# Storing the residual rows to the output early and adding the experts' results with an accumulating scatter

## The edit

x1 is stored from `rows` to the output group by group, after VectorE has written it and ahead of its normalisation in place, which waits until the store has landed. The stores go out on SyncE's queue, each ahead of the next group's load. The sorted row in DRAM becomes four words (token number, two zeros, probability) instead of 260. The experts' stage no longer reads or rebuilds x1: ScalarE writes probability times product, and GpSimd scatters it to the output with an addition done by the DMA, without an addition of its own. The ring of these products is eight tiles deep instead of four. The load of the hidden layer's weights (`fw1_parts`) and the writes of padding rows stand on SyncE behind the last store of x1.

```diff
--- before.py
+++ after.py
@@ -185,7 +185,7 @@
         m.wd_dram = nc.dram_tensor("wd_dram", [WDITEMS, P, 2 * 512], F16, kind="Internal").ap()
         m.table_dram = nc.dram_tensor("table_dram", [NP_, 2 * C], F16, kind="Internal").ap()
         m.adj_dram = nc.dram_tensor("adj_dram", [NADJ, P, P, NT], F16, kind="Internal").ap()
-        m.sorted_rows = nc.dram_tensor("sorted_rows", [(NEXP + 1) * REG, RW], F32, kind="Internal").ap()
+        m.sorted_tags = nc.dram_tensor("sorted_tags", [(NEXP + 1) * REG, TAGS], F32, kind="Internal").ap()
         m.sorted_h = nc.dram_tensor("sorted_h", [NEXP * REG + P, HID], F32, kind="Internal").ap()
         m.s_chain, m.chained = m.sem("chain"), 0
         args = Names()
@@ -1708,6 +1708,7 @@
     done = [-(-(t0 + k) // 2) for t0, k in groups]
     gw = m.gw
     m.s_normed = S("g_normed")
+    s_stored = [S(f"g_stored{q}") for q in range(RG)]
     assert take.next <= m.work + 6144
     def sync(sp):
         def load(q):
@@ -1719,14 +1720,26 @@
                 sp.dma_start(xr[:LAST, at, :], a.x[t0 * P:N, :]).then_inc(s_in[q % RG], 16)
             sp.dma_start(xnr[:, at:at + k, :], m.xn_dram[t0 * P:(t0 + k) * P, :].rearrange("(t p) c -> p t c", p=P)).then_inc(s_in[q % RG], 16)
 
+        def store(q):
+            t0, k = groups[q]
+            sp.wait_ge(s_x1, done[q])
+            if q >= RG:
+                sp.wait_ge(s_stored[q % RG], 16 * (q // RG))
+            if t0 + k < NT:
+                sp.dma_start(a.out[t0 * P:(t0 + k) * P, :].rearrange("(t p) c -> p t c", p=P), m.rows[:, t0:t0 + k, 0:C]).then_inc(s_stored[q % RG], 16)
+            else:
+                sp.dma_start(a.out[t0 * P:N, :], m.rows[:LAST, t0, 0:C]).then_inc(s_stored[q % RG], 16)
+
         for q in range(RG):
             load(q)
         for q in range(len(groups) - RG):
-            sp.wait_ge(s_x1, done[q])
+            store(q)
             load(q + RG)
             if q == 3:
                 sp.dma_start(gw.wg_raw[:, :, :], a.fwg.rearrange("(k p) e -> p k e", p=P)).then_inc(gw.s_par, 16)
                 sp.dma_start(gw.bg[:, :], bass.AP(a.fbg.tensor, 0, [[0, P], [1, NEXP]])).then_inc(gw.s_par, 16)
+        for q in range(len(groups) - RG, len(groups)):
+            store(q)
         sp.dma_start(m.w1[:, :, :, :].rearrange("p n h c -> p n (h c)"), m.w1_dram.rearrange("n p f -> p n f")).then_inc(gw.s_w1, 16)
         sp.wait_ge(s_h, len(pairs))
 
@@ -1805,8 +1818,7 @@
                 logit_weights()
         for q in range((len(pairs) - 1) // 2 - 1, len(groups)):
             shifts(q)
-        dve.reciprocal(m.rows[:, :, C + 1], rs3[:, :])
-        dve.tensor_copy(m.rows[:, :, C + 2], mv3[:, :, 0])
+        dve.memset(m.rows[:, :, C + 1:C + 3], 0.0)
 
     def scalar(act, beside):
         def affine(q):
@@ -1819,6 +1831,7 @@
         def normalise(q):
             t0, k = groups[q]
             act.wait_ge(s_shift3, q + 1)
+            act.wait_ge(s_stored[q % RG], 16 * (q // RG + 1))
             for i in range(t0, t0 + k):
                 act.activation(m.rows[:, i, 0:C], m.rows[:, i, 0:C], ACT.Identity, bias=shift3[:, i:i + 1], scale=rs3[:, i:i + 1]).then_inc(m.s_normed, 1)
 
@@ -1974,7 +1987,8 @@
 REG = 6400
 MAXT = 56
 assert MAXT * P >= N + NEXP * (P - 1) - P + 1 and REG >= NP_ + P
-RW = C + 4
+TAGS = 4
+RW = C + TAGS
 NQ = -(-NT // QT)
 NPAIR = -(-NT // 2)
 CHUNKS = NQ * KH
@@ -2049,7 +2063,7 @@
 
         eng.dma_start(m.sorted_h[at, :].rearrange("p (b c) -> p b c", c=C),
                       prow[:, 0:C].unsqueeze(1).to_broadcast([P, HID // C, C])).then_inc(s_padded, 16)
-        eng.dma_start(m.sorted_rows[at, :], prow[:, :]).then_inc(s_padded, 16)
+        eng.dma_start(m.sorted_tags[at, :], prow[:, C:]).then_inc(s_padded, 16)
 
     def pair_cols(p):
 
@@ -2144,12 +2158,12 @@
                     pool.indirect_dma_start(m.sorted_h, bass.IndirectOffsetOnAxis(ap=slot[:, QT * i + j:QT * i + j + 1], axis=0),
                                             turned[buffer_of[i]][:, j, :, :, :].rearrange("p b k w -> p (b k w)"), None).then_inc(s_hscat[buffer_of[i]], 16)
 
-            def scatter_rows(i, some=slice(None)):
+            def scatter_tags(i, some=slice(None)):
                 pool.wait_ge(s_prob, i + 1)
                 for j in range(tiles(i))[some]:
                     t = QT * i + j
-                    pool.indirect_dma_start(m.sorted_rows, bass.IndirectOffsetOnAxis(ap=slot[:, t:t + 1], axis=0),
-                                            rows[:, t, :], None).then_inc(s_scat[part_of(i)], 16)
+                    pool.indirect_dma_start(m.sorted_tags, bass.IndirectOffsetOnAxis(ap=slot[:, t:t + 1], axis=0),
+                                            rows[:, t, C:], None).then_inc(s_scat[part_of(i)], 16)
 
             lead.gpsimd(pool, {})
             for i in range(NQ + 1):
@@ -2162,8 +2176,8 @@
                     wait_turned(pool, KH * i)
                     scatter_turned(i - 1)
                     if i == NQ:
-                        scatter_rows(i - 2, slice(1, None))
-                    scatter_rows(i - 1, slice(0, 1) if i == NQ - 1 else slice(None))
+                        scatter_tags(i - 2, slice(1, None))
+                    scatter_tags(i - 1, slice(0, 1) if i == NQ - 1 else slice(None))
             for n in range(3):
                 pool.wait_ge(s_hscat[n], 16 * sum(tiles(i) for i in range(NQ) if buffer_of[i] == n))
                 pool.wait_ge(s_scat[n], 16 * in_part(n))
@@ -2481,8 +2495,8 @@
     back = m.at("back", m.rows_at, [P, HB, 4, KH, 32], F32)
     assert 4 * HB * HID <= 16 * RW * 4
     take = Place(m, m.rows_at + 24 * RW * 4)
-    r = take("in_rows", [P, BODY, RW], F32)
-    x1t, part, outt = (take(n, [P, HB, C], F32) for n in ("x1_rows", "part_rows", "out_rows"))
+    tags = take("in_tags", [P, BODY, TAGS], F32)
+    part = take("part_rows", [P, BODY, C], F32)
     token = take("token", [P, BODY], I32)
     assert take.next <= m.ff_at
     take = Place(m, m.ff_at + 8192)
@@ -2490,7 +2504,7 @@
     h_hi, h_lo = take("h16_hi", [P, HB, KH, P], F16), take("h16_lo", [P, HB, KH, P], F16)
     assert take.next <= m.r5 + 9120
     S = m.sem
-    s_turn, s_high, s_low, s_down, s_part, s_out, s_used = (S("j_" + n) for n in ("turn", "high", "low", "down", "part", "out", "used"))
+    s_turn, s_high, s_low, s_down, s_part, s_used = (S("j_" + n) for n in ("turn", "high", "low", "down", "part", "used"))
     s_token = S("j_token")
     s_row = [S(f"j_row{q}") for q in range(BODY)]
     s_kept = [S(f"j_kept{q}") for q in range(BODY)]
@@ -2519,7 +2533,6 @@
                 sp.dma_start(kept[32 * h:32 * h + 32, q, :].rearrange("p (b w) -> p b w", b=4), from_[h]).then_inc(s_kept[q], 16)
 
     def gpsimd(pool):
-        pool.sem_inc(s_out, HB)
         pool.sem_inc(s_used, BODY)
 
         pool.wait_ge(m.s_again, 1)
@@ -2529,13 +2542,11 @@
             if i >= HB:
                 pool.wait_ge(s_st[q % HB], 16 * (i // HB))
                 pool.sem_inc(s_used, 1)
-            pool.tensor_tensor(token[:, q:q + 1], r[:, q, C:C + 1].bitcast(I32), m.again[:, i:i + 1], ALU.add).then_inc(s_token, 1)
+            pool.tensor_tensor(token[:, q:q + 1], tags[:, q, 0:1].bitcast(I32), m.again[:, i:i + 1], ALU.add).then_inc(s_token, 1)
+            pool.wait_ge(s_token, i + 1)
             pool.wait_ge(s_part, i + (HB + 1))
-            pool.tensor_tensor(outt[:, q % HB, :], part[:, q % HB, :], x1t[:, q % HB, :], ALU.add).then_inc(s_out, 1)
-            pool.wait_ge(s_out, i + (HB + 1))
-            pool.wait_ge(s_token, i + 1)
             pool.indirect_dma_start(a.out, bass.IndirectOffsetOnAxis(ap=token[:, q:q + 1], axis=0),
-                                    outt[:, q % HB, :], None, bounds_check=N - 1, oob_is_err=False).then_inc(s_st[q % HB], 16)
+                                    part[:, q, :], None, bounds_check=N - 1, oob_is_err=False, compute_op=ALU.add).then_inc(s_st[q % HB], 16)
         for s in s_st:
             pool.wait_ge(s, 16 * (MAXT // HB))
 
@@ -2565,7 +2576,7 @@
         def load_row(i, q):
             at = act.value_load(m.tile_row[0:1, bass.ds(i, 1)], min_val=0, max_val=NEXP * REG)
             act.wait_ge(s_used, i + 1)
-            act.dma_start(r[:, q, :], m.sorted_rows[bass.ds(at, P), :]).then_inc(s_row[q], 16)
+            act.dma_start(tags[:, q, :], m.sorted_tags[bass.ds(at, P), :]).then_inc(s_row[q], 16)
 
         def high(i, q):
             act.wait_ge(s_turn, i + 1)
@@ -2578,10 +2589,9 @@
             if n is None or n + 4 < MAXT:
                 load_row(i + 4, (q + 4) % BODY)
             act.wait_ge(s_row[q], k * 16 + 16)
-            act.wait_ge(s_out, i + 1)
-            act.activation(x1t[:, q % HB, :], r[:, q, 0:C], ACT.Identity, bias=r[:, q, C + 2:C + 3], scale=r[:, q, C + 1:C + 2])
+            act.wait_ge(s_used, i + 1)
             act.wait_ge(s_down, i + (HB + 1))
-            act.activation(part[:, q % HB, :], m.ps[:, q % HB, 0:C], ACT.Copy, scale=r[:, q, C + 3:C + 4]).then_inc(s_part, 1)
```

(1 more changed line is left out.)

## The program it belongs to

```python
def reference(x, src, dst, W1, g1, b1, W2, g2, b2, fW1, fb1, fWg, fbg, fWd, fbd):   # x: 6250 x 256, 100000 edges
    def gnn(x):                       # two graph convolutions with batch norms
        h = relu(batchnorm(gcn_conv(x, W1), g1, b1))
        h = batchnorm(gcn_conv(h, W2), g2, b2)
        return relu(h + x)
    def ffn(xf):                      # 8 experts, every token goes to the best one
        H = gelu(xf @ fW1 + fb1)      # 6250 x 1024
        probs = softmax(H @ fWg + fbg)
        assign = argmax(probs)
        out = 0
        for e in range(8):
            y = H @ fWd[e] + fbd[e]
            out = out + where(assign == e, probs[:, e] * y, 0)
        return out
    x = x + gnn(layernorm(x))         # this x is called x1 below
    return x + ffn(layernorm(x))
```

## The kernel as it stood

| what | before |
|---|---|
| time, median of 3 runs | 1641.89 us |
| lowest to highest | 1637.73 to 1642.34 us |
| span of the profiled execution | 1907.0 us |
| PE (TensorE matmul) busy | 1557.8 us, 82% |
| DVE (VectorE) busy | 1104.1 us, 58% |
| POOL (GpSimd) busy | 984.3 us, 52% |
| ACT (ScalarE) busy | 824.5 us, 43% |
| moved by DMA | 359.14 MB, mean 188 GB/s |

### One profiled run, no edit

How to read it: one execution, slowest core, us unless ns; L and a number is a source line. 1 busy time by engine, 2 the same in 40 slices (tenths; PEclk the granted TensorE clock), 3 DMA queues, 4 the chain that set the end, 5 groups by cost and what they waited for, 6 DMA issues and landing times. The chain is left out here.

```text
span 1907.0 us, 34432 instructions
## 1 busy us (share of the span) xinstructions
PE 1557.8 (82%) x10941; PEld 1058.3 (55%) x10942; DVE 1104.1 (58%) x3885; ACT 824.5 (43%) x1557; POOL 984.3 (52%) x1085
## 2 busy tenths in 40 slices
PE   7344989878988899897588888888977998958998
PEld 7322545444544459795255545454555665536776
DVE  8664767756766666673022333333247676767775
ACT  5432434333433345573123332222138776745665
POOL 2433566656666600155566666666312455555776
PEclk9566999989999999899699999899989999978999
DMA  9253455545555530046577888788558733349993
GB/s 330 54 196 104 162 161 182 164 156 163 174 170 160 164 111 11 0 163 203 166 243 251 287 284 292 265 281 268 181 157 282 267 140 140 138 179 240 276 282 88
DMA packets 206713, 359.14 MB, mean 188 GB/s; under 512 B 30484, under 2 KB 132959, under 8 KB 206312
## 3 DMA queue, kind: packets, MB, share of 16 engines
q1 hardware_dynamic: 154072, 223.72, 35.8%
q0 software_dynamic: 44432, 126.17, 21.1%
q10 hardware_dynamic: 8064, 7.46, 1.8%
HBM read 228.46 MB, written 129.72 MB: 188 GB/s over the span
## 5 line engine op out<-in xcount | busy, mean ns | idle before, releaser
L1335 POOL DMA_INDIRECT grows<-table_dram,gsrc x663 | 643.4, 971 | 432.1 <-issue 188.6
L1267 PE MATMUL ps<-table,adj 128*128 128x512 f16 x2891 | 747.2, 397 | 47.4 <-issue 42.6
L1267 PEld LDWEIGHTS ps<-table,adj 128*128 128x128 f16 x2891 | 392.0, 144 | 257.2 <-issue 95.3
L977 DVE TENSOR_SCALAR oh_r<-iota_r,keyrem 127x128 f16<-127x128 f16 x780 | 206.5, 268 | 135.6 <-PE ps L994 68.5
L1010 ACT ACTIVATE adj<-ps 128x735 f16<-128x735 uint8 (+1 forms) x270 | 190.1, 749 | 205.7 <-PE ps L994 133.4
L978 DVE TENSOR_SCALAR oh_k<-iota_k,keyrem 127x98 f16<-127x98 f16 (+1 forms) x780 | 251.1, 325 | 0.0
L1088 DVE SCALAR_TENSOR_TENSOR tmp_d<-ps,roots,tmp_d 128x256 f32<-128x256 f32 x30 | 14.5, 484 | 294.5 <-ACT tmp_d L1294 201.9
L1216 PE MATMUL ps<-grows,oh_g 128*128 128x512 f16 x663 | 165.1, 384 | 0.9 <-DMA grows<-table_dram,gsrc 0.9
L994 PE MATMUL ps<-oh_k,oh_r 128*128 128x98 f16 x780 | 91.3, 203 | 85.9 <-issue 33.5
L2557 PE MATMUL ps<-wd,h_hi 128*128 x896 | 152.0, 275 | 10.7 <-DVE h_lo L2604 10.7
L994 PEld LDWEIGHTS ps<-oh_k,oh_r 128*128 128x128 f16 x780 | 71.9, 101 | 124.4 <-issue 75.9
(11 more groups left out here) (419 smaller groups left out, 2985.5 us busy)
## 6 DMA issues: line engine op xcount, KB each, us to landing
kept<-sorted_h SPq DMA_DIRECT2D x224, 128.0 KB
adj_dram<-adj SPq DMA_DIRECT2D x60, 367.5 KB
adj<-adj_dram SPq DMA_DIRECT2D x56, 367.5 KB
adj_dram<-adj SPq DMA_DIRECT2D x30, 551.2 KB
cv_raw<-fwd SPq DMA_DIRECT2D x64, 256.0 KB
adj<-adj_dram SPq DMA_DIRECT2D x28, 551.2 KB
table_dram<-table SPq DMA_DIRECT2D x13, 896.0 KB, 4.1
grows<-table_dram,gsrc POOLq DMA_INDIRECT x663
```

Of the source, the lines that this page charges most:

```text
L977: dve.tensor_scalar(a.oh_r[some, n % OHR, i % ROLES, :], m.iota_r[some, :], m.keyrem[some, 1, j, w:w + 1], None, ALU.is_equal)
L1267: last = pe.matmul(acc, adj[:, :, c], table[:, c, :], start=c == 0, stop=c == NT - 1)
L1335: pool.indirect_dma_start(m.grows[:, n % GR, j, :], None, m.table_dram, bass.IndirectOffsetOnAxis(ap=m.gsrc[:, g, part * BT + j:part * BT ...
```

## A guess before measuring

The prediction took the first stage as near the DMA engines' top and TensorE as pacing the second and third. Its terms, 5 + 5 - 2 - 3 = +5 us, gave 1647 us, range 1630 to 1664 us.

## Timing with the edit

Slower: a run takes 0.75% more time than it did.

The changed kernel takes 1653.41 us (median of 4 runs, 1650.05 to 1656.03) against 1641.56 us before: ratio 1.0075, 95% interval 1.0060 to 1.0089, so about 12 us, or 0.75%, slower.

What follows compares the result with a forecast made beforehand.

Steps and rivals of the forecast that it cites:

- Bytes in the first stage: First stage: 6.4 MB of added stores make a four-tile group take 4.5 us against about 3.65 us, plus 5 us.
- ScalarE's wait for each store to land: First stage: ScalarE must await each store but sits behind a ring of groups, so nothing more is counted.
- The weights' load behind the last store: Before the hidden layer: first hidden product moves by about 7 us, some 2 us return through ScalarE's backlog, plus 5 us.
- The middle stage: Second stage: scatters stay as many, only smaller, and TensorE sets the pace, so nothing changes.
- The start of the experts' stage: Third stage's start: without the wide rows beside it, the third hidden tile arrives perhaps 2 us sooner.
- The end: Third stage's end: GpSimd's lag of 5 us goes, a read-modify-write landing gives back about 2, minus 3 us.
- The accumulating scatter as the danger to the experts' stage: Third stage: if accumulation takes DMA much longer per row, it turns DMA-bound and time passes 1665 us; no separate chance.

## Looking back

### Why the change costs 12 us, and where the prediction stood

The main cause is the storing of x1 to the output (6.4 MB) in a stage whose loads already filled many slices with 340 to 390 GB/s, with the hidden layer's weights queued behind the last of these stores. With the stores and their waits left out, and the rest of the change kept, the kernel took 1637.0 us, 16.4 us less than the changed one and 4.9 us less than the one before. So the change is a loss of about 16 us from the stores and a gain of about 5 us from the rest. (The trace of the kernel before is stretched in its earlier and middle stages, so the 237.6 us that its middle stage shows are not used.)

The forecast was slower by 5 us, 1647 us with 1630 to 1664 us as the range; 1653.4 us lies in the range and on the side forecast, but the loss is more than twice as large. The range is 34 us wide, and its width holds the result rather than the sum. The chances (0.32 faster, 0.24 same, 0.44 slower) leaned to slower and did not decide for it. Point by point:

- Bytes in the first stage, forecast as +5 us: the mechanism was right, the size was wrong, and this is the step that failed. The distance from the first to the last write of x1 was 58.1 us in the changed kernel and 53.8 us in two variants that store as many bytes (one stores zeros, one ends with a plain scatter), against 44.4 us without stores: 9 to 14 us. Storing only a quarter of the bytes, with every wait kept, gave 48.9 us and took 9.5 us off the time. Part of the miss is arithmetic. The forecast set 4.5 us per group of four tiles against 3.65 us; ten groups still have a load behind them, and ten times the difference is 8.5 us, not 5; with the 3.8 us per group that the trace of before has (45.4 us for twelve groups) it is 7 us. (The 386 GB/s named as the top is also not quite that: one slice of before stands at 394 GB/s.) The other part is the rate: the forecast divided by 350 GB/s throughout, and the mean over the stage was 283 GB/s (1158.4 to 1222.7 us). A load is issued only when x1 of an earlier group is done, so a late load delays x1, which delays the next load; this chain is read from the program and was not isolated. What the traces show is that the median landing of a load of `xn_ring` went from 5.0 us without stores to 8.2 us, and TensorE's waits for it from 1.0 us before to 13.7 us. With each load issued ahead of its store these waits fell to 0.9 us, but the distance only to 51.5 us, as ScalarE then waited for the stores. So how much the bytes cost and how much their place ahead of the loads is open.
- TensorE's clock, which the forecast left out. In this trace TensorE pauses while the loads are late, and then works for a stretch at the lower level. Busy time in stretches of 5 us of the changed kernel (us, PE, PEld, DVE, ACT, POOL, granted clock, DMA share, GB/s):

```profile
1186.00:1191.00 5.00, 3.69 (x34) 3.41 (x33) 4.12 (x16) 5.00 (x10) 1.76 (x2) 1.00 0.76 191
1191.00:1196.00 5.00, 1.22 (x11) 1.00 (x10) 3.21 (x12) 4.58 (x9) 1.01 (x1) 0.87 1.01 319
1196.00:1201.00 5.00, 4.78 (x23) 4.35 (x24) 1.86 (x9) 0.54 (x1) 0.00 (x0) 0.50 1.09 385
...
1226.00:1231.00 5.00, 0.00 (x0) 0.02 (x1) 0.60 (x5) 4.33 (x8) 0.00 (x0) 0.50 1.06 367
1231.00:1236.00 5.00, 4.99 (x15) 2.43 (x16) 0.68 (x1) 1.38 (x2) 0.00 (x0) 0.53 1.16 223
```

TensorE was busy for 1.22 us in 1191 to 1196 and did the next stretch at 0.50, which is 1.2 GHz; the same after its idle stretch ahead of the hidden layer (0.53). The whole first stage of the changed kernel, and then that of the variant without the stores:

```profile
1158.40:1222.70 64.30, 43.37 (x302) 39.55 (x302) 39.62 (x145) 39.29 (x68) 11.82 (x12) 0.82 0.86 283
```

```profile
1159.10:1209.60 50.50, 36.53 (x302) 33.44 (x302) 39.59 (x145) 39.24 (x68) 11.82 (x12) 0.94 0.86 273
```

For the same 302 matmuls TensorE was busy for 43.4 us at a mean clock of 0.82, against 36.5 us at 0.94. So of the 13.8 us that the stage is longer, 6.8 us are slower work and the rest is more idle time. With the stores of zeros the busy time was 39.6 us and with the plain scatter 40.9 us, 3 to 4 us more than without stores. The idle time comes first and the slower work follows it, so this is a split of the time and not of the cause.
- ScalarE's wait for each store to land, forecast as nothing: confirmed for this order of issue. Storing zeros of the same size from elsewhere, without this wait, took 1.0073 times the kernel before, against 1.0075. With the loads issued ahead of the stores ScalarE did wait for the stores, 14.8 us in all.
- The weights' load behind the last store, forecast as 7 us of delay of which 2 us come back: the delay was 7.7 us (8.3 us against 0.6 us from the last x1 to the first hidden product). Issuing the load ahead of the last three stores took 7.2 us off the time, to within 3 to 4 us. How much came back otherwise is not settled. The middle stage, first to last hidden product, was 212.9 to 215.2 us in the five traces whose weights came late and 215.8 and 216.7 us in the two whose weights came in time, so 0.6 to 3.8 us may have returned there, and the forecast's 2 us can stand.
- The middle stage, forecast as unchanged by the smaller scatters: nothing speaks against it, but since the trace of the kernel before is stretched there, no run shows it directly.
- The start of the experts' stage, forecast as -2 us: missed. The third hidden tile arrived 25.5 us after the last hidden product, where it was 26.4 us before, but the first expert product came after 29.1 us, where it was 28.9 us before. ScalarE began to issue its first four reads of sorted rows later, 22.6 us after the last hidden product against 18.4 us, and converted the first tiles only behind them. In the variant without stores the first expert product came after 27.5 us, in the one with the weights early after 27.4 us. What makes ScalarE late was not tested.
- The end, forecast as -3 us: from the last scaled product to the end 8.1 us before and 4.6 us after, -3.5 us. GpSimd's addition is gone, so its last scatter starts 1.3 us after the product instead of 5.6 us. The forecast gave back 2 us of this for a slower landing, which no trace backed; from the start of the last scatter to the end it was 2.6 us before and 3.2 us after, and 2.6 us with the plain scatter, so 0.6 us.
- The accumulating scatter as the danger to the experts' stage: it did take 28.8% of the DMA engines, where the scatter of the kernel before took 12.4% and a plain one in its place 10.8%, but that plain scatter left the time at 1.0076 times the kernel before, against 1.0075. TensorE was busy for 134 of 136 us there, before and after, and the reads of sorted rows had fallen from 17.8% of the engines to 2.5%.

Against the kernel before, the traces give +8 to +13 us for the first stage, +7.7 us for the weights, 0.6 to 3.8 us of that returned in the middle stage, about nothing at the start of the experts' stage and -3.5 us at the end: 9 to 16 us, where the times say 12.

The Trainium skill, page "DMA: Bandwidth & Descriptors", section "Where 436 GB/s comes from", puts the limit of transfers between HBM and SBUF at about 358 GB/s per core, which is half of what two cores share. Here one core works, and its trace goes above that number: many slices of 1.5 us stand at 370 to 386 GB/s, with 304 GB/s as the mean over 60 us. What sets the highest rate in this stage was not tested.

The same page of the Trainium skill, section "SWDGE vs HWDGE vs iDMA", says that accumulation during a DMA is for transfers that GpSimd issues; the trace agrees so far as all 56 accumulating scatters stand on GpSimd's queue, at a median of 2.04 us each.

### What to carry to other kernels

Before moving bytes to another stage, look at the DMA rate of that stage and not at the mean of the kernel: here the reads saved were in a stage where TensorE was busy for 134 of 136 us, and the bytes added were in one where TensorE then waited for loads. When a store is put on a queue, ask what stands behind it: one load of 1 MB that no longer ran ahead of its need cost 7 us, and moving it back was a change of one line. Add to the waits of a starved TensorE what the lower clock costs afterwards: here 3 to 7 us of slower work beside 5 to 7 us of idle time. And multiply out an estimate per group by the number of groups.

### What the runs showed of the hardware

- An accumulating scatter of 128 rows of 1 KB to DRAM took GpSimd 2.04 us to issue (0.99 us plain) and landed in 5.5 us; it used three times the packets (7776 against 2592) and 2.7 times the share of the DMA engines for the same 6.41 MB. All but about 0.6 us at the very end was hidden here.
- Writing a sorted row of 16 bytes took GpSimd as long to issue as one of 1040 bytes: 0.97 us against 0.98 us (medians of 49).
- After a stretch of 5 us with 1.22 us of matmuls the next stretch ran at a granted clock of 0.50, which is 1.2 GHz.
